# Softmax sums by 24 products with ones behind the weighted values, and normalisation in the same group

### What does this kernel compute?

```python
Q = (q @ W_q.T + b_q).reshape(B, Lq, 16, 32).transpose(0, 2, 1, 3)
K = (k @ W_k.T + b_k).reshape(B, Lk, 16, 32).transpose(0, 2, 1, 3)
V = (v @ W_v.T + b_v).reshape(B, Lk, 16, 32).transpose(0, 2, 1, 3)
scores = einsum('bhqd,bhkd->bhqk', Q, K) / sqrt(32)
scores = where(mask, -inf, scores)
out = einsum('bhqk,bhkd->bhqd', softmax(scores), V)
x = x + tanh(g_xattn[0]) * (out.transpose(0, 2, 1, 3).reshape(B, Lq, 512) @ W_o.T + b_o)
# q = layernorm(x); then the same x goes through layernorm, the gate and the experts
```

### What does the change do?

The products with ones move into `weigh_values`: straight behind the 24 products with values, TensorE multiplies all six tiles of `prob` by ones (24 products). GpSimd's sums, the tile `acc` and `sum_probs` are gone. `weigh_values` stands directly behind the second round of maxima, ahead of the gate's product, and the shares of the projections are dealt out anew over four stretches in place of five. VectorE normalises at the end of the same group. Some other work changes places: on VectorE the low half of a key chunk goes ahead of the second maximum, in the first group another goes ahead of the statistics; on ScalarE the copies `x_hi` and `gate_copy` go ahead of the last two exponentials.

```diff
--- before.py
+++ after.py
@@ -64,7 +64,7 @@
 T_EPI = ["op", "rT", "rm", "pos"]
 
 
-SHARES = ((2, 3, 2, 5, 4), (2, 2, 0, 4, 4), (2, 3, 5, 2, 4), (2, 2, 4, 2, 2))
+SHARES = ((2, 3, 3, 8), (3, 2, 1, 6), (2, 3, 4, 7), (2, 2, 4, 4))
 
 
 def t_index(b, kind, name):
@@ -161,7 +161,6 @@
         vv = [sb(f"vv{i}", [KT, NT, D]) for i in range(2)]
 
         prob = sb("prob", [P, NT, NQ])
-        acc = sb("acc", [KT, 2, NQ])
         shift = sb("shift", [KT, NQ])
         diag = sb("diag", [LQ, GH, LQ], F32R)
         mx = sb("mx", [LQ, GH])
@@ -241,8 +240,8 @@
         s_ready, s_used, p_ready = sem("s_ready"), sem("s_used"), sem("p_ready")
         max_ready, max_used, diag_ready = sem("max_ready"), sem("max_used"), sem("diag_ready")
         shift_ready, qb_hi, qb_ready = sem("shift_ready"), sem("qb_hi"), sem("qb_ready")
-        sum_step, pv_done, norm_step = sem("sum_step"), sem("pv_done"), sem("norm_step")
-        pv_read, gbo_ready, ln1_done, ln2_done = sem("pv_read"), sem("gbo_ready"), sem("ln1_done"), sem("ln2_done")
+        pv_done, norm_step = sem("pv_done"), sem("norm_step")
+        gbo_ready, ln1_done, ln2_done = sem("gbo_ready"), sem("ln1_done"), sem("ln2_done")
         t_ready = A["t_ready"]
         ln1_step, ln1_pow, xt_hi, xt_lo = sem("ln1_step"), sem("ln1_pow"), sem("xt_hi"), sem("xt_lo")
         qs_ready, qt_step, m_used = sem("qs_ready"), sem("qt_step"), sem("m_used")
@@ -251,7 +250,7 @@
         pos_step, idx_ready = sem("pos_step"), sem("idx_ready")
 
         NCONST = 14
-        N_LN1, N_LN2, N_POW, N_GATE, N_POS, N_NORM, N_QT, N_SUM = 2, 2, 4, 7, 9, 2, 1 + NG, 3
+        N_LN1, N_LN2, N_POW, N_GATE, N_POS, N_NORM, N_QT = 2, 2, 4, 7, 9, 2, 1 + NG
 
         def sync(sp):
             flat = prob[:, :, :].rearrange("p t n -> p (t n)")
@@ -490,15 +489,11 @@
                                          vv[par][:, t, c * P + h * DK:c * P + (h + 1) * DK],
                                          prob[0:KT, t, h * LQ:(h + 1) * LQ], start=(t == 0), stop=(t == NT - 1),
                                          tile_position=(0, h * DK))
-                last.then_inc(pv_read, 1)
-
-            def sum_probs(G):
-
-                wait(pe, sum_step, N_SUM * (G + 1))
-                for h in range(GH):
-                    last = pe.matmul(po[h * DK:(h + 1) * DK, P:P + LQ], ones[0:KT, 0:DK],
-                                     acc[:, 0, h * LQ:(h + 1) * LQ], start=True, stop=True,
-                                     tile_position=(0, h * DK))
+                for t in range(NT):
+                    for h in range(GH):
+                        last = pe.matmul(po[h * DK:(h + 1) * DK, P:P + LQ], ones[0:KT, 0:DK],
+                                         prob[0:KT, t, h * LQ:(h + 1) * LQ], start=(t == 0), stop=(t == NT - 1),
+                                         tile_position=(0, h * DK))
                 last.then_inc(pv_done, 1)
 
             def out_product(b, kind, prev):
@@ -558,8 +553,6 @@
                                 unit(base + at // DC, (at % DC,))
 
                     scores(G, g, par, (0, 1))
-                    if g or prev:
-                        sum_probs(G - 1)
                     project(0)
                     scores(G, g, par, (2,))
                     if g == 0 and more:
@@ -581,11 +574,10 @@
                         q_transposes(b, kind, b + 1)
                     project(2)
                     next_max(1)
+                    weigh_values(b, G, par, g)
                     if g == 1 and prev:
                         gate_product(b, kind, b - 1)
                     project(3)
-                    weigh_values(b, G, par, g)
-                    project(4)
                     if g < NG - 1 or more:
                         broadcast_shift(b, kind, f"bc{g}", G + 1)
 
@@ -617,7 +609,6 @@
                 iteration(2 * i + 1, "mid", 1)
             iteration(B - 2, "mid", 0)
             iteration(B - 1, "last", 1)
-            sum_probs(NG * B - 1)
             out_product(B, "epi", B - 1)
             gate_transposes(B, "epi", B - 1)
             gate_product(B, "epi", B - 1)
@@ -723,11 +714,12 @@
                         ln2_apply(b - 1)
                     if g == 2 and prev:
                         gate_exps(b - 1)
-                    exps(b, G, (1, 2, 3, 4, 5))
+                    exps(b, G, (1, 2, 3))
                     if g == 0 and more:
                         x_hi(b, kind, b + 1)
                     if g == 1 and prev:
                         gate_copy(b, kind, b - 1)
+                    exps(b, G, (4, 5))
                     if more:
                         unit(b + 1, g // 2, 0 if even else UK, 1 - par)
                     if follow:
@@ -802,8 +794,7 @@
 
                 if 0 in pairs:
                     dve.wait_ge(shift_ready, G + 1)
-                    wait(dve, pv_read, G)
-                    wait(dve, sum_step, N_SUM * G - 1)
+                    wait(dve, pv_done, G)
                 for pair in pairs:
                     for r in range(NR):
                         dve.wait_ge(s_ready, NT * G + NR * pair + r + 1)
@@ -946,14 +937,12 @@
                     shifted(G, (2,))
                     if g == 0 and more:
                         x_lo(b, kind, b + 1)
-                    if g or prev:
-                        normalise(G - 1, (g - 1) % NG)
                     if g == 2 and prev:
                         chosen = choices(b, kind, b - 1)
                     next_max(0)
-                    next_max(1)
                     if keys:
                         key_lo(b + 1, g // 2, 0, 1 - par)
+                    next_max(1)
                     if g == 3 and prev:
                         slots_of(chosen, b - 1)
                     if g == 2 and more:
@@ -965,12 +954,13 @@
                     if g == 0 and prev:
                         residual(b, kind, b - 1)
                     next_max(3)
+                    if keys and g == 0:
+                        key_lo(b + 1, g // 2, 1, 1 - par)
                     if g == 0 and prev:
                         ln2_stats(b - 1)
-                    if keys and g == 0:
-                        key_lo(b + 1, g // 2, 1, 1 - par)
                     if keys:
                         key_lo(b + 1, g // 2, 2, 1 - par)
+                    normalise(G, g)
                     if g == 1 and prev:
                         gate(b, kind, b - 1)
                     if g == 2 and prev:
@@ -1015,7 +1005,6 @@
                 iteration(2 * i + 1, "mid", 1)
             iteration(B - 2, "mid", 0)
             iteration(B - 1, "last", 1)
-            normalise(NG * B - 1, NG - 1)
             residual(B, "epi", B - 1)
             ln2_stats(B - 1)
             gate(B, "epi", B - 1)
@@ -1073,15 +1062,6 @@
                     pool.tensor_tensor(dst[:, :, :], f32(src[:, c, :]).unsqueeze(1).broadcast_to([P, RH, LQ]),
                                        blockm[:, :].unsqueeze(2).broadcast_to([P, RH, LQ]), ALU.mult).then_inc(done, 1)
 
-            def sum_tiles(G):
-
-                pool.wait_ge(p_ready, NT * (G + 1))
-                wait(pool, pv_done, G)
-                s = Chain(pool, sum_step, N_SUM * G)
-                s.link(pool.tensor_tensor(acc[:, :, :], prob[0:KT, 0:2, :], prob[0:KT, 2:4, :], ALU.add))
-                s.link(pool.tensor_tensor(acc[:, :, :], acc[:, :, :], prob[0:KT, 4:6, :], ALU.add))
-                s.then(pool.tensor_tensor(acc[:, 0, :], acc[:, 0, :], acc[:, 1, :], ALU.add))
-
             def ctx_lo(b, half):
                 pool.wait_ge(c_hi, 2 * b + half + 1)
                 pool.tensor_tensor(cl[half][:, :, :], craw[:, :, :], f32(ch[half][:, :, :]), ALU.subtract).then_inc(c_lo, 1)
@@ -1136,7 +1116,6 @@
                         lay_queries(G + 1, g + 1)
                     elif more:
                         lay_queries(G + 1, 0, nxt=b + 1)
-                    sum_tiles(G)
                     if g == 3 and more and not (isinstance(b, int) and b == B - 2):
                         power1(b + 2)
                     if g == 0 and prev:
```

### Where does the old version spend its time?

The page is one execution under the profiler, slowest core; times in us unless marked ns, Lnnn a source line. Parts: engine busy times, 40 slices in busy tenths (PEclk is TensorE's granted clock), DMA queues, the critical chain, the costliest instruction groups (busy, mean ns, idle before and its releaser), DMA issues.

```text
span 1918.6 us, 37631 instructions
## 1 busy us (share of the span) xinstructions
PE 1742.0 (91%) x13506; PEld 1408.8 (73%) x13507; DVE 982.5 (51%) x2157; ACT 856.0 (45%) x1485; POOL 1059.2 (55%) x787
## 2 busy tenths in 40 slices
PE   6999999999999999999999972999999999999990
PEld 5677667667777667767766751988999899898880
DVE  3555566566566566566656673234323342433425
ACT  3444445445555454444544450345344453544420
POOL 2354555554555465455455462567565585766764
PEclk9999999999999999999999985999999999999995
DMA  5221222223123123123122033345344364544545
GB/s 201 80 62 38 91 80 70 69 69 95 44 69 99 39 69 103 36 77 95 58 81 69 14 115 130 127 156 194 134 157 143 125 205 167 186 159 147 194 119 180
DMA packets 103422, 208.37 MB, mean 109 GB/s; under 512 B 11344, under 2 KB 62224, under 8 KB 102652
## 3 DMA queue, kind: packets, MB, share of 16 engines
q1 hardware_dynamic: 90364, 173.96, 28.1%
q0 software_dynamic: 10880, 28.34, 4.8%
q10 hardware_dynamic: 2048, 4.33, 0.7%
HBM read 149.03 MB, written 57.54 MB: 108 GB/s over the span
## 4 chain that ended last, share of the span: by engine, by line
PE 78%; DVE 9%; issue 6%; ACT 5%; DMA 2%; POOL 1%; DVEq 0%; POOLq 0%; ACTq 0%; SPq 0%
PE ph L1368 17%; PE py L1381 6%; PE py L1380 6%; PE py L1382 6%; PE pa L372 5%; PE psc L474 5%; PE pa L374 4%; PE pa L373 4%; PE pa L364 4%; PE pt L509 4%; PE po L489 3%; PE pa L365 3%; PE pa L366 3%; PE pt L422 2%; ACT prob L682 2%
## 5 line engine op out<-in xcount | busy, mean ns | idle before, releaser
L1530 POOL TENSOR_TENSOR wl<-wraw,wh 128x1024 fp32r<-128x1024 f32 x172 | 409.0, 2398 | 172.7 <-ACT wh L1410 168.2
L1465 DVE CAST hh<-ph 128x384 fp32r<-128x384 f32 x176 | 98.2, 558 | 406.5 <-ACT ph L1425 406.5
L1081 POOL TENSOR_TENSOR acc<-prob 122x800 f32<-122x800 f32 x64 | 121.8, 1902 | 305.9 <-ACT prob L682 304.5
L682 ACT ACTIVATE prob<-prob,mkey 122x400 f32<-122x400 f32 x384 | 217.2, 619 | 113.8 <-DVE prob L810 113.8
L1368 PE MATMUL ph<-xh,wh 128*128 128x384 f32 (+1 forms) x704 | 224.4, 319 | 10.9 <-issue 10.9
L1425 ACT ACTIVATE ph<-ph,b 128x384 f32<-128x384 f32 x176 | 97.6, 554 | 301.8 <-PE ph L1368 301.6
L810 DVE TENSOR_TENSOR prob<-psc,shift 122x400 f32<-122x400 f32 x256 | 134.9, 569 | 178.2 <-PE psc L474 177.8
L1368 PE MATMUL ph<-xh,wl 128*128 128x384 f32 (+1 forms) x704 | 224.1, 318 | 0.0
L1368 PE MATMUL ph<-xl,wh 128*128 128x384 f32 (+1 forms) x704 | 223.5, 317 | 0.0
L364 PE MATMUL pa<-ch,wkh 128*128 128x366 f32 x512 | 193.0, 377 | 32.6 <-DVE kl L820 19.1
L1380 PE MATMUL py<-wh,hh 128*128 128x512 f32 x464 | 183.4, 395 | 2.6 <-DVE hl L1467 2.6
(11 more groups left out here) (183 smaller groups left out, 3959.7 us busy)
## 6 DMA issues: line engine op xcount, KB each, us to landing
wraw<-in_W SPq DMA_DIRECT2D x176, 512.0 KB, 4.4
expert_slots<-zero SPq DMA_DIRECT2D x32, 1024.0 KB, 9.7
craw<-in_ctx SPq DMA_DIRECT2D x16, 732.0 KB, 5.5
craw<-in_ctx SPq DMA_DIRECT2D x16, 712.0 KB, 5.4
xr<-expert_slots SPq DMA_DIRECT2D x10, 768.0 KB
expert_slots<-y POOLq DMA_DIRECT2D x7, 768.0 KB, 4.0
xn<-in_x SPq DMA_DIRECT2D x16, 200.0 KB
x<-in_x SPq DMA_DIRECT2D x16, 200.0 KB
```

The lines of the kernel that those rows point to most:

```text
L682: act.activation(prob[0:KT, t, :], prob[0:KT, t, :], ACT.Exp, bias=mkey[:, bass.ds(NT * b + t, 1)], scale=SCALE).then_inc(p_ready, 1)
L1530: pool.tensor_tensor(wl[j % RING][:, :, :], wraw[(j // 2) % RAW][:, :, j % 2, :], f32(wh[j % RING][:, :, :]), ALU.subtract).then_inc(e_lo, 1)
```

### What were the times without the change?

| | |
|---|---|
| median of 3 runs | 1921.84 us (1921.05 to 1922.92) |
| the profiled execution's own time | 1920.14 us |
| its span in the profile | 1918.6 us |
| granted clock of TensorE, mean | 0.964 |
| busy: TensorE matmul, weight load | 91%, 73% |
| busy: VectorE, ScalarE, GpSimd | 51%, 45%, 55% |

### Did it help?

The kernel now needs 2.0% more time.

The changed kernel takes 1959.66 us (median of 4 runs, 1958.10 to 1959.89) against 1921.44 us of before (also 4 runs): a ratio of 1.0196, with a 95% interval of 1.0178 to 1.0214. It is 38 us slower. The profiled execution took 1958.1 us, with a span of 1956.6 us and a mean granted clock of 0.959, against 0.964 before.

A forecast was written before the change was run, and what follows sets the result against it. TensorE was taken to bound the attention, almost without a gap: 44 us of matmul time added against 54 us of waits removed leaves 10 us gained, so 1912 us, range 1898 to 1930; faster 0.62, same 0.18, slower 0.20.

The forecast's parts named there:

- 44 us of matmul time added: TensorE, attention: 24 products with ones, +1.17 us per group, less about 0.3 and 0.2 removed; net +0.7, over 64 groups +44.
- 54 us of waits taken away: TensorE's attention waits: gains of 24, 18, 12 and about 3 us, sum 57, less 3, leaving 54 us.
- less 3 for new waits: TensorE in the attention: 3 us taken off the summed gain of 57 us for waits the new order might bring.
- The output product's 27.3 us: TensorE's wait for VectorE's late normalisation; done a group earlier it is long ready, so 24 us gained.
- the key projections' 14.9: TensorE's wait of 14.9 us goes, as VectorE's low key halves move ahead of a maximum and the statistics.
- the query product's 6.8: TensorE's wait of 6.8 us at the query product goes by the earlier copy; with the gate's wait 12 us gained.
- the gate's 3.8: TensorE's wait of 3.8 us at the gate goes by weighted values ahead of it; 12 with the query product's.
- 3 us for the refilling of the array: TensorE behind the key projections' waits: refilling the array raises that gain from 14.9 to 18 us.
- 3 for the output product: 3 us of the output product's wait kept, as the low part of x, freeing the PSUM tile, then holds it.
- a way to the slower side: Waits only move, output product to low part of x, keys to ScalarE's copies: 25 us gained, 1941 us; slower 0.20.

### Why was the prediction wrong?

The forecast was 1912 us, 10 us faster: 44 us of matmul time added, 54 us of waits taken away. Measured were 1959.66 us, 38 us slower. The main cause is a collision between VectorE and GpSimd that the change brought about: a 0.29 us instruction of VectorE, the scaling of the gate's weights, met a 3.34 us subtraction of GpSimd and lasted as long as that, 3.36 us, in 13 of the 16 batches. TensorE then waited 3.6 us each time, 46.5 us in all, and ran at half its clock for some us behind it. With VectorE's gate work put ahead of the normalisation, and nothing else changed, the kernel took 1886.25 us; with VectorE's order left as it was and GpSimd's subtraction held back until the choices are made, 1891.42 us.

- **The step that failed** was "less 3 for new waits": the forecast took only 3 us off its gain for waits that the new order might bring. The normalisation in the same group puts 1 us of work in front of the gate's weights. Before, these and the choices (which experts each row goes to) ended at 602.56, as GpSimd's subtraction began (602.53); after, the scaling began 0.01 us behind its start. The forecast asked whether TensorE's products would find their inputs ready, and did not ask what else moves on VectorE, and beside what. The new wait came to 52.5 us, with 6 us from the last batch in it.
- **What two engines do to each other was to be read in the profile of before.** There a comparison of VectorE of the same size, 100x8, all in SBUF (`gone`), took 1.64 us at the median, beside GpSimd's sums, and 0.23 us in the one execution that had no work of GpSimd beside it (rows below). No wait of TensorE named it, but it showed what such an overlap does. The Trainium skill, "SBUF — State Buffer", section "Who interferes with whom", says that GpSimd and some instructions of VectorE share a pair of ports and that the second to issue fully blocks until the first is done. The traces agree: 3.36 us beside 3.34, and 2.35 beside 2.34 for a comparison with two inputs in SBUF, while the subtractions of the shifts, with one input from PSUM, kept their durations (0.57 us at the median before and after).

```profile
612.13 1.91 POOL L1082 TENSOR_TENSOR acc<-acc,prob 122x800 f32<-122x800 f32 x1
612.43 1.65 DVE L917 TENSOR_SCALAR gone<-rankv,cum 100x8 f32<-100x8 f32 x1
L917 DVE TENSOR_SCALAR gone<-rankv,cum x16: 231/1641/1906, 195.8 to 1172.2; 100x8 f32<-100x8 f32 x16
```

- **The clock was left out of the sum.** Without the collision the kernel is 73.4 us faster, more than the wait of 52.5, of which 2.6 remained. After two of the waits of 3.6 us the granted clock shows 1.2 GHz for 3.4 us and for 6.4 us; a batch, between the starts of the weighted values, is 72.2 us (in three batches 73.5) against 67.05 without the collision, 5.2 us longer for a wait of 3.6. The kernel before paid the same on a small scale: in 5 of 14 batches the output product ran at half the clock after its wait of 1.9 us (granted clock 0.50 from 836 to 838 us), 5.37 us in place of 3.68, which is 1.7 us each time or 8.5 us in all.

```profile
834.34 5.37 PE L509 MATMUL pt<-wo,ot 128*100 128x512 f32 x8 [1.87 <-DVE ot L835]
```

- **The removed waits were right.** The output product's 27.3 us, the key projections' 14.9, the query product's 6.8 and the gate's 3.8 are down to 1.3 us. What the forecast added to them is another matter: 3 us for the refilling of the array behind the key projections' waits rests on no row that it shows, and no run takes it apart. In the trace before, the next product starts 0.27 us behind such a wait and 0.17 us elsewhere in a series, but only 15 of the 29 waits stand inside a series, which makes some 1.5 us.
- **The added matmul time was right in kind, and priced too dear by some 9 us.** It was priced at 1.17 us per group, which held the switch to the next products as well. With sums of one key tile alone, 20 of the 24 products left out, each group was 0.86 us shorter, so that 24 cost 1.03 us, or 66 us in 64 groups in place of 75. The rows without the collision say the same: values and ones together take 2.19 us (581.80 to 583.99), against 1.17 for the values alone before.
- **Without the collision the change is worth 36 us (1886.25 against 1922.12, the median of seven runs of the kernel before), not 10.** A batch at full clock is 67.05 us in place of 68.87; in 14 batches that is 25 us, and the clock of the kernel before is 8.5 more. Of the 26 us between 36 and 10, this clock is thus 8.5. The rest can be put down to the dear price, 9, and to the waiting that the forecast kept in reserve, 3 for the output product and 3 for new waits, since from 300 to 1000 us TensorE then has no wait at all. That split is an estimate: no run separates it, and 2 or 3 us are left over.

The forecast named a way to the slower side, that the old waits would only move to other inputs of the same products, with 1941 us. That was not what happened either: none of those came back.

### What carries over to other kernels?

Before moving work on VectorE, look at what GpSimd does at the place where it will land, and at small instructions of VectorE that are long at times (minimum against maximum): a tiny one, all in SBUF, can last as long as GpSimd's instruction beside it. A wait on TensorE can cost more than its length, for the clock that follows: here waits of 3.6 us did, and some of 1.9 us. When a change takes away the waits that it was to take away and the kernel is slower all the same, look for the one new wait at the top of the list, and move that before giving the change up: here one block of lines turned 2.0% slower into 1.8% faster.

### What did the runs show of the hardware?

The blocked time stands in the profile as busy time of the blocked instruction, not as a wait: VectorE's busy time rose by 26 us with the same 2157 instructions, and it is the spread of a line (0.29 to 3.36 us) that gives it away. The 26 us are a balance: the scaling alone takes 40 us more in its 16 executions, while `gone`, with no sums of GpSimd beside it any more, takes 21 us less. A delay of about a microsecond on VectorE decided between 0.29 and 3.36 us. And the products with ones, at 21.5 ns a pass, cost their full pitch on TensorE: taking 20 of 24 away gave back 0.86 us per group in the product rows, and 0.84 us by the length of a batch.
